# Mixture-of-experts results stored by slot and gathered per token in the next stage

### What is the reference?

```python
def _L0_ffn_ref(x, gate_w, gate_b, W1, b1, W2, b2):      # x: layernorm of [2500, 256]; E = 8 experts, H = 512
    probs = jax.nn.softmax(xf @ gate_w + gate_b, axis=-1)
    top2_vals, top2_idx = jax.lax.top_k(probs, 2)
    cw = zeros((N, 8)).at[arange(N)[:, None], top2_idx].add(top2_vals)
    # over the experts:
        h = jax.nn.gelu(xf @ w1 + bb1, approximate=False)
        y = h @ w2 + bb2
        acc = acc + we[:, None] * y
...
x = x + _L0_ffn_ref(_layernorm(x)[None], ...)[0]
xn = _layernorm(x, axis=-1)
x = x + _L1_gnn_ref(xn, edge_index, ...) + _L1_mix_ref(xn[None], ...)[0]
# the front of layer 1 computes from xn, per node: h = xn @ W (512), its two scores per head (h . a), and q, k, v
```

### What does the change do?

Expert results are no longer scaled and added by stores; each block is stored plainly at its slot in `y_table`. The front of layer 1 gathers, for each token, its two rows, multiplies them by their weights and adds them to `x`, which stays in SBUF. The slot table now holds tokens only and is made with float16 one-hots. Statistics are taken in groups of tiles inside the front's loop. The score weights are formed in the expert stage.

```diff
-            sp.dma_start(st.x_acc[0:NP, :]..., st.x[:, :]...).then_inc(x_kept, 16)
-            sp.dma_start(st.x_acc[NP:NP + P, :], st.x[:, 0:D]).then_inc(x_kept, 16)
...
-            for q in range(PART):      # PART = 4, ten chunks of pairs each
-                link.inc(dve.tensor_tensor(lo_hot[:, c, :], ..., ALU.is_equal))
-                link(dve.tensor_tensor(hi_hot[:, c, :], ..., ALU.is_equal))
-                link.inc(dve.tensor_tensor(hi_val[:, c, 0], hi_hot[:, c, :], ...token..., ALU.mult))
-                link(dve.tensor_tensor(hi_val[:, c, 1], hi_hot[:, c, :], ...weight..., ALU.mult))
-                dve.sem_inc(hot_ready, 1)
+            for c in range(NCH):       # NCH = 40; lo_hot, hi_val, iota_l, block_h are float16
+                dve.tensor_scalar(lo_hot[:, c], iota_l[:, :], lo[:, c:c + 1], None, ALU.is_equal)
+                last = dve.tensor_scalar(hi_val[:, c], block_h[:, :], hi[:, c:c + 1], named[:, c:c + 1], ALU.is_equal, ALU.mult)
+                if c % CP == CP - 1:   # CP = 4
+                    last.then_inc(hot_ready, 1)
...
-                last = pe.matmul(p_inv[:, 0:2 * NBM], lo_hot[:, c, :], hi_val[:, c, :, :]..., ...)
+                last = pe.matmul(p_inv[:, 0:NBM], lo_hot[:, c], hi_val[:, c], start=c == 0, stop=c == NCH - 1)
...  # moe0
-            def scatter(k):
-                pool.wait_ge(y_scaled, k + 1)
-                if k:
-                    pool.wait_ge(scattered, 16 * k)
-                pool.indirect_dma_start(st.x_acc, ...to_tok..., yo[:, k % RY], None, compute_op=ALU.add).then_inc(scattered, 16)
...
+            for k in range(NBM):
+                sp.wait_ge(y_taken, k + 1)
+                sp.dma_start(st.y_table[k * P:(k + 1) * P, :], yb[:, k % RY]).then_inc(y_stored[k % RY], 16)
...
-                dve.tensor_scalar(yo[:, k % RY], yb[:, k % RY], st.slot_w[:, k:k + 1], None, ALU.mult).then_inc(y_scaled, 1)
+            def score_weights(side, k):        # called after blocks 4, 8, 12 and 16
+                link(dve.tensor_tensor(wa_t..., st.w_h1[:, k]..., part, ALU.mult))
+                link(dve.tensor_reduce(st.w_a1[:, k, side * H:(side + 1) * H], wa_t..., AX, ALU.add))
...  # front1
+RB = 4
+GROUPS = [(0, 1), (1, 2), (2, 4), (4, 8), (8, 14), (14, 20)]
+FIRST = {lo: n for n, (lo, _) in enumerate(GROUPS) if n >= 2}
...
+            for t in range(T):                 # GpSimd
+                if t >= RB:
+                    pool.wait_ge(x_added, t - RB + 1)
+                for n in range(2):
+                    at = n * T + t
+                    pool.indirect_dma_start(back[:, t % RB, n], None, st.y_table, ...pair_slot[:, at:at + 1]...)
...
+            def measure(lo, hi):               # VectorE
+                for t in range(lo, hi):
+                    x = st.x[:, t * D:(t + 1) * D]
+                    dve.wait_ge(came_back[t % RB], 32 * (t // RB + 1))
+                    link(dve.scalar_tensor_tensor(out=x, in0=back[:, t % RB, 0], scalar=st.weight[:, 0, t:t + 1], in1=x, op0=ALU.mult, op1=ALU.add))
+                    link(dve.scalar_tensor_tensor(out=x, in0=back[:, t % RB, 1], scalar=st.weight[:, 1, t:t + 1], in1=x, op0=ALU.mult, op1=ALU.add))
+                    dve.sem_inc(x_added, 1)
+                    link.inc(dve.bn_stats(stats[:, t * 6:(t + 1) * 6], x))
+                ...                            # seven small operations: mean and variance of the group
+                dve.sem_inc(var_ready, 1)
...
+            for n in range(2):
+                measure(*GROUPS[n])
+                invert(n)                      # waits for ScalarE's root, then the reciprocal
+                norm(n)
             for t in range(T):
                 take(t)
+                starting = FIRST.get(t + 2)
+                if starting is not None:
+                    measure(*GROUPS[starting])
+                    invert(starting)
                 if t + 2 < T:
                     norm(t + 2)
                 features(t)
```

More of the change, by code:

```diff
@@ L1288, in route0 @@
         sel = sb("sel_m", [P, 2, T, NE])
-        weight = sb("weight_m", [P, 2, T])
+        weight = st.weight
         order = sb("order_m", [P, NE])
@@ L1295, in route0 @@
         block_n = sb("block_n_m", [P, NBM])
-        spare = sb("spare_m", [P, 1])
+        iota_l = sb("iota_l_m", [P, P], F16)
+        block_h = sb("block_h_m", [P, NBM], F16)
         tot = sb("tot_m", [P, NE, NCH])
@@ L1305, in route0 @@
         slot = sb("slot_m", [P, NCH])
-        slot_i = sb("slot_i_m", [P, NCH], I32)
+        slot_i = st.pair_slot
+        block_i = sb("block_i_m", [P, NCH], I32)
         part_i = sb("part_i_m", [P, NCH], I32)
@@ L1309, in route0 @@
         lo = sb("lo_m", [P, NCH])
[L1310 to L1314, removed]
+        lo_hot = sb("lo_hot_m", [P, NCH, P], F16)
+        hi_val = sb("hi_val_m", [P, NCH, NBM], F16)
         after = sb("after_m", [1, NBM, NE])
@@ L1325, in route0 @@
         consts = sem("consts_m")
-        x_kept = sem("x_kept")
         xn_kept = sem("xn_kept")
@@ L1340, in route0 @@
         block = ctx.enter_context(nc.Block())
-        NCONST = 8
-        PART = 4
-        CP = NCH // PART
+        NCONST = 9
+        CP = 4
         def load_experts(sp, experts):
@@ L1353, in _ @@
         def _(sp):
-            sp.dma_start(st.x_acc[0:NP, :].rearrange("(t p) d -> p t d", p=P),
-                         st.x[:, :].rearrange("p (t d) -> p t d", d=D)).then_inc(x_kept, 16)
-            sp.dma_start(st.x_acc[NP:NP + P, :], st.x[:, 0:D]).then_inc(x_kept, 16)
             load_experts(sp, range(NE // 2))
@@ L1364, in _ @@
             sp.dma_start(st.b2_all[:, :], io["L0_ffn_b2"].rearrange("e d -> (e d)").partition_broadcast(P)).then_inc(st.moe_w_in, 16)
-            sp.wait_ge(x_kept, 32)
             sp.wait_ge(xn_kept, 16 * (T // BT))
@@ L1371, in _ @@
                       allow_small_or_imprecise_dtypes=True).then_inc(consts, 1)
-            pool.iota(token[:, :, :], pattern=[[0, 2], [P, T]], base=1, channel_multiplier=1,
+            pool.iota(token[:, :, :], pattern=[[0, 2], [P, T]], base=-(NP // 2), channel_multiplier=1,
                       allow_small_or_imprecise_dtypes=True).then_inc(consts, 1)
@@ L1375, in _ @@
                       allow_small_or_imprecise_dtypes=True).then_inc(consts, 1)
-            pool.iota(spare[:, :], pattern=[[0, 1]], base=NP + 1, channel_multiplier=1,
+            pool.iota(iota_l[:, :], pattern=[[1, P]], base=0, channel_multiplier=0,
+                      allow_small_or_imprecise_dtypes=True).then_inc(consts, 1)
+            pool.iota(block_h[:, :], pattern=[[1, NBM]], base=0, channel_multiplier=0,
                       allow_small_or_imprecise_dtypes=True).then_inc(consts, 1)
@@ L1441, in _ @@
             link.inc(dve.tensor_scalar(part_i[:, :], slot_i[:, :], P - 1, None, ALU.bitwise_and))
-            link(dve.tensor_scalar(slot_i[:, :], slot_i[:, :], 7, None, ALU.logical_shift_right))
+            link(dve.tensor_scalar(block_i[:, :], slot_i[:, :], 7, None, ALU.logical_shift_right))
             link.inc(dve.tensor_copy(lo[:, :], part_i[:, :]))
-            link(dve.tensor_copy(hi[:, :], slot_i[:, :]))
-            for q in range(PART):
[L1446 to L1455, removed]
-                dve.sem_inc(hot_ready, 1)
+            link(dve.tensor_copy(hi[:, :], block_i[:, :]))
+            named = token[:, :, :].rearrange("p n t -> p (n t)")
+            for c in range(NCH):
[3 more added lines that the diff above has]
+                    last.then_inc(hot_ready, 1)
             link(dve.tensor_tensor(after[:, :, :], cum[0:1, :].unsqueeze(1).broadcast_to([1, NBM, NE]),
@@ L1462, in _ @@
             dve.wait_ge(inverted, 1)
[L1463 to L1467, removed]
+            link(dve.tensor_scalar(st.from_tok[:, :], p_inv[:, 0:NBM], float(NP // 2), None, ALU.add))
         @block.scalar
@@ L1513, in _ @@
                     pe.wait_ge(hot_ready, c // CP + 1)
-                last = pe.matmul(p_inv[:, 0:2 * NBM], lo_hot[:, c, :], hi_val[:, c, :, :].rearrange("p n b -> p (n b)"),
-                                 start=c == 0, stop=c == NCH - 1)
+                last = pe.matmul(p_inv[:, 0:NBM], lo_hot[:, c], hi_val[:, c], start=c == 0, stop=c == NCH - 1)
             last.then_inc(inverted, 1)
+HID1 = 64
+HF = H * HID1
 def moe0(nc, io, st):
     RX = 6
-    RY = 3
+    RY = 4
     with ExitStack() as ctx:
@@ L1529, in moe0 @@
         yb = sb("yb_g", [P, RY, D])
-        yo = sb("yo_g", [P, RY, D])
+        a_b = sb("a_b1", [P, H, 2 * HID1])
+        wa_t = sb("wa_t1", [P, HF])
         p_x = ps("p_xg", [P, 2, 512])
@@ L1543, in moe0 @@
         y_taken = sem("y_taken_g")
-        y_scaled = sem("y_scaled_g")
-        scattered = sem("scattered")
+        y_stored = [sem(f"y_stored{r}") for r in range(RY)]
+        wa_in = sem("wa_in")
+        wa = sem("wa")
         block = ctx.enter_context(nc.Block())
@@ L1554, in gather @@
```

(100 more changed lines are left out.)

### What does the profiler show before the change?

How to read it: one execution, slowest core, us unless ns; L and a number is a source line. 1 busy time by engine, 2 the same in 40 slices (tenths; PEclk the granted TensorE clock), 3 DMA queues, 4 the chain that set the end, 5 groups by cost and what they waited for, 6 DMA issues and landing times. The chain is left out here.

```text
span 2333.3 us, 31472 instructions
## 1 busy us (share of the span) xinstructions
PE 2060.0 (88%) x9471; PEld 1300.2 (56%) x9471; DVE 1366.5 (59%) x2817; ACT 733.9 (31%) x1960; POOL 1111.5 (48%) x1109
## 2 busy tenths in 40 slices
PE   8999959899898886899959688888887989999999
PEld 3455524444444455666636476666665855565565
DVE  7685557777778665333344498888887842112121
ACT  4322211212111221233312455555553333323322
POOL 5788867776666700355520377777774410000000
PEclk9999979999999995799979899999999999999999
DMA  4143333333333527233331488888886300000000
GB/s 131 44 123 115 107 102 102 103 103 94 93 95 90 93 19 255 39 57 60 50 102 51 148 250 239 241 238 242 240 238 131 111 1 0 10 10 0 10 9 8
DMA packets 123653, 242.14 MB, mean 104 GB/s; under 512 B 27767, under 2 KB 77950, under 8 KB 120798
## 3 DMA queue, kind: packets, MB, share of 16 engines
q0 software_dynamic: 61120, 160.41, 27.5%
q1 hardware_dynamic: 62366, 79.71, 10.6%
HBM read 196.43 MB, written 43.45 MB: 103 GB/s over the span
## 5 line engine op out<-in xcount | busy, mean ns | idle before, releaser
L2258 PE MATMUL p_ag<-rows_g,oh_g 128*128 128x260 f32 x1488 | 397.2, 407 | 76.9 <-issue 55.6
L2012 POOL DMA_INDIRECT rows_g<-g_table,row_src x372 | 352.8, 948 | 233.9 <-POOLq L97 120.9
L822 POOL DMA_INDIRECT rows<-h_table,row_rel x372 | 361.8, 973 | 151.9 <-issue 100.4
L2258 PEld LDWEIGHTS p_ag<-rows_g,oh_g 128*128 128x128 f32 x1488 | 256.4, 192 | 106.5 <-issue 81.3
L2624 DVE SCALAR_TENSOR_TENSOR x<-p_yf,cw_f,x 128x256 f32<-128x256 f32 (+1 forms) x160 | 66.4, 477 | 278.6 <-PE p_yf L2784 278.6
L1077 PE MATMUL p_agg<-rows,oh 128*128 128x256 f32 x744 | 196.1, 398 | 25.2 <-DVE x L873 25.1
L2120 DVE TENSOR_TENSOR rows_g<-rows_g,p_e 128x2048 f32<-128x2048 f32 x93 | 211.8, 2278 | 0.0
L348 POOL DMA_INDIRECT slot_table<-rec_f,idx x140 | 177.3, 1267 | 41.7 <-issue 41.7
L1077 PEld LDWEIGHTS p_agg<-rows,oh 128*128 128x128 f32 x744 | 132.3, 191 | 88.9 <-DVE x L873 42.2
L942 DVE TENSOR_TENSOR fT<-a_sb,p_sel 128x512 f32<-128x512 f32 x200 | 128.5, 684 | 76.2 <-ACT a_sb L1038 43.0
L2784 PE MATMUL p_yf<-f,h_f 128*128 128x256 f32 (+1 forms) x640 | 145.7, 381 | 0.8 <-ACT h_f L2676 0.8
(11 more groups left out here) (468 smaller groups left out, 3505.9 us busy)
## 6 DMA issues: line engine op xcount, KB each, us to landing
h_table<-h_out SPq DMA_DIRECT2D x20, 1024.0 KB, 4.4
where_g<-d_table SPq DMA_DIRECT2D x93, 128.0 KB, 4.3
w<-in_L_ffn_W SPq DMA_DIRECT2D x16, 512.0 KB, 9.0
rows<-h_table,row_rel POOLq DMA_INDIRECT x372, 2.8
rows_g<-g_table,row_src POOLq DMA_INDIRECT x372
g_table<-row SPq DMA_DIRECT2D x20, 260.0 KB, 2.0
f<-in_L_ffn_W SPq DMA_DIRECT2D x16, 256.0 KB, 6.4
xT_table<-xT SPq DMA_DIRECT2D x20, 128.0 KB, 1.7
```

What stands on the lines that cost most here:

```text
L822: pool.indirect_dma_start(rows[:, r, j], None, st.h_rows, bass.IndirectOffsetOnAxis(ap=st.row_rel[:, at:at + 1], axis=0)).then_inc(gathere ...
L2012: pool.indirect_dma_start(rows[:, r, j], None, st.g_table, bass.IndirectOffsetOnAxis(ap=st.row_src[:, at:at + 1], axis=0)).then_inc(gather ...
L2258: last = pe.matmul(p_a[:, k % NS, h, 0:HALF], oh[:, r, j], rows[:, r, j, h * HALF:(h + 1) * HALF], start=j % SUP == 0, stop=j % SUP == SUP ...
```

### How fast was the old version?

| | |
|---|---|
| median of 3 | 2339.45 us |
| profiled execution | 2335.1 us, span 2333.3 us, mean granted clock 0.958 |
| TensorE busy | 2060.0 us, 88% of the span |
| VectorE / ScalarE / GpSimd busy | 59% / 31% / 48% |
| routing, expert stage, front of layer 1 | about 870-946, 947-1184, 1186-1314 us of the span |
| adding stores, 47 | 1.58 us each on GpSimd, 82.1 us of idle time between them, waiting for the one before |
| gathers of single rows | 0.95 us each on GpSimd, 2.8 us from issue to landing |

### Did it help?

Change in run time: +0.19%.

The changed kernel takes 2344.48 us (median of 31 runs, 2338.29 to 2346.22) against 2339.15 us before (median of 31, 2333.86 to 2348.36). The ratio is 1.0019, with a 95% interval of 1.0012 to 1.0026: slower by about 0.2%. The profiled execution took 2345.79 us, with a span of 2344.0 us.

The account below looks back on a forecast made before the run. TensorE was taken to bound the kernel before and after. Routing -8, expert stage -3, between stages -10, front's sums +29 and clock +8 gave +16 us, taken as +9 since stops may hide: 2348 us, range 2330 to 2361.

Parts of the forecast that it names:

- two terms: Whole kernel: gains of 8 us in routing, 3 in expert stage, 10 between stages; losses of 29 and 8 in front.
- In the expert stage the adding stores are not what TensorE waits for; 3 us.: Expert stage: TensorE does not wait for the adding stores, so dropping them gains only 3 us.
- Between the stages 10 us earlier.: Last expert result to front's product of tile 1: tile 1 starts near 1198 instead of 1208.08, 10 us earlier.
- the forecast's own terms (2, 2, 4, 4, 1.5, 6 and 5 us): Between stages: store, new stage, two gathers, one tile's sum and statistics, turning, tile 0's half-clock products, group of two tiles.
- The routing 8 us shorter.: Routing: float16 slot-table matmuls hide behind VectorE's one-hots, so the table is ready some 8 us earlier.
- The front's chain has no slack, so sums ahead of the features stop TensorE: 29 us, and 8 more for the clock.: Front of layer 1: VectorE work beyond 0.6 us stops TensorE; groups cost 7 + 11 + 11 = 29 us, slower clock 8.
- Part of the stops may hide, so +9 rather than +16.: Whole kernel: terms sum to +16 us, but +9 is taken since part of TensorE's stops in the front may hide.
- The way to the other side: the stops cost 15 us and the clock holds, near 2331.: Front: strongest way to a faster kernel; groups overlap TensorE's queue, cost 15 us, clock holds, near 2331; faster had chance 0.22.

### Why the forecast of the time held and its sum did not

The forecast was 2348 us, slower by 0.4%; measured were 2344.48 us, slower by 0.19% (ratio 1.0019, 1.0012 to 1.0026). The direction came out, but the result lies within 0.3% of the time before, to which the forecast gave a chance of 0.27, against 0.51 for slower. And two terms were wrong in opposite ways: 39.0 us were gained where 21 were forecast, and 43.4 us were lost where 37 were. That the time fell so close to the forecast is luck.

**The main cause of the outcome.** The change gains 22.6 us in the expert stage, 11.3 us between the stages and 5.1 us in the routing, together 39.0, and gives 43.4 us back in the front of layer 1. There VectorE sums the gathered rows of 2, 4, 6 and 6 tiles in one go, ahead of the features for which TensorE's next product waits. TensorE stands for 3.90 us (counted between the stages, ahead of tile 1) and then for 6.49, 10.17 and 14.86 us, and takes 3.42 to 3.75 us after each stop for a product of 1.88 us. Of the 43.4 us, 31.5 are the three later stops, 7.0 the four products at half clock, and 3.2 four waits of 0.79 us in the tile after each stop; the last 1.7 us are not assigned. That this is the cause was shown by moving the sums of 12 of these 18 tiles behind the features, one tile per block: TensorE's waits fell from 33.8 to 15.5 us and the kernel from 2338.12 to 2318.47 us, with the block's period at 5.40 us. Another 4.7 us of the longest stop were GpSimd's clearing of an accumulator, shown by cutting the clearing in parts and sending them off later: 14.86 us became 10.13, and the front 4.1 us shorter.

**Step by step.**

- *In the expert stage the adding stores are not what TensorE waits for; 3 us.* This step failed: the stage became 22.6 us shorter. TensorE was busy for 46 to 47 of 50 us, and its own list of waits held 18.5 us in the whole stage, so it looked like the limit. But an engine that is released a little late in many blocks still shows as nearly always busy. The pace was GpSimd's: an adding store of 1.58 us, a gather of 0.98 us behind it in the same queue and the wait for the store to land, 4.5 us per block, against the 4.10 us that TensorE needs. A late store makes the gather of a later block late, and TensorE waits for its rows. The profile of before had said it: 47 stores, each waiting for the one before, with 82.1 us of such waits. The count of matmuls tells it too: in the two 50 us from 1000 us on there were 195 and 198 before and 220 and 219 after, 12% more, while the busy time rose by 7% (46.2 and 47.1 to 50.0). With two accumulators in turn, so that a store waits for the last but one, the kernel before fell from 2338.89 to 2308.79 us and its expert stage from 225.5 to 203.9 us, with all adding stores left in (the second accumulator was not read back).

- *Between the stages 10 us earlier.* Right in size: measured 11.3. But the forecast's own terms (2, 2, 4, 4, 1.5, 6 and 5 us) add up to 24.5 us, which puts tile 1 at 1194.5 and 13.6 us earlier, not near 1198; measured from the last result were 26.8 us. A store and a new stage took 1147.15 - 1143.31 = 3.8 us (estimated 4), the gathers until the first sum 5.4 (estimated 4).

- *The routing 8 us shorter.* Right in kind, too large: 5.1. The matmuls did go behind VectorE (0.34 us for four of them, then a wait of 1.13 us for VectorE), but the 80 small VectorE operations went off every 0.18 us on average, 14.6 us in all, 0.8 us more than the 13.8 us of the 16 wide ones before. What was saved is TensorE's tail behind them. How much of that is float16 and how much the halved table (47 columns in place of 94) no run separates.

- *The front's chain has no slack, so sums ahead of the features stop TensorE: 29 us, and 8 more for the clock.* The mechanism was right, the size short: 43.4 us in place of 37. A tile's two adds and statistics took 1.48 us, not 1.3: a fused add with both inputs in SBUF is 0.48 us, where the forecast took the 0.42 us of one that reads PSUM. The single stops of the groups of 4 and 6 tiles were put at 7 and 11 us and measured 6.49 and 10.17; the clock fell as assumed (7.0 us in four products, 8 forecast). What was missing is the 4.7 us that the last group stood behind the clearing, and that ScalarE reloads its table for the exponents after each root (1.28 us, right ahead of the exponents on which the features wait; TensorE waits 0.79 us in that tile).

- *Part of the stops may hide, so +9 rather than +16.* None hid. The cut was a hedge without a row behind it, and it came nearer to the measured time only because a gain of 22.6 us had been taken for 3.

- *The way to the other side: the stops cost 15 us and the clock holds, near 2331.* Its terms give 2339 - 21 + 15 = 2333. It did not come about: the clock was 0.78 and 0.54 in the two 10 us around the longest stop, and the stops in the loop were 31.5 us, with 3.90 before it.

### What carries over to other kernels?

A share of 93% does not make an engine the limit. Divide the stage by its blocks and compare that period with each engine's own work and waits per block: a queue whose work and whose waits for its own transfers fill the whole period, as GpSimd's 4.5 us did, sets the pace, however small the busiest engine's listed waits are. A queue that waits for the busiest engine instead, as GpSimd did for 79 of 100 us after the change, does not. When work moves from a queue to an engine that feeds the busiest one, place it behind what that engine hands over, in its idle time in each block, and not in front of it in batches: 1.48 us of sums per tile, for 12 tiles, cost the kernel 19.7 us ahead of the features and left the block at 5.40 us behind them.

### What did the runs show of the hardware?

A VectorE operation on six elements per partition (scalar form, SBUF to SBUF) took 5.03 us beside GpSimd's clearing of 8.78 us and ended with it, while fused adds of 256 elements, also from SBUF to SBUF, ran beside the same clearing at 0.48 us. With the clearing elsewhere it took 0.17 us. The trace of the kernel before has it too, where the same clearing ran beside the variance:

```profile
1186.38 8.77 POOL L1769 MEMSET acc<- 128x10400 f32 x1 [6.71 <-POOLq L97]
...
1193.61 0.20 DVE L109 TENSOR_TENSOR mean<-stats 128x20 f32<-128x20 f32 x1
...
1194.05 1.13 DVE L112 TENSOR_SCALAR mean<-mean 128x20 f32<-128x20 f32 x1
```

The clearing ends at 1195.15 and the operation at 1195.18. The Trainium skill, in "SBUF — State Buffer" under "Who interferes with whom", says that VectorE and GpSimd share a pair of ports as an exclusive lock, and that the scalar forms can enter a mode that needs it, while a VectorE operation with two SBUF inputs meets only a GpSimd operation that reads SBUF. By that rule the clearing, which only writes, should stop the one and not the other, and the trace agrees with both: 5.03 us and 0.48 us. One small fused operation with two SBUF inputs shows 4.89 us in the changed kernel; it stood behind the scalar form in VectorE's order, so it says nothing against this.

The adding stores were chained for a reason. The Trainium skill, in "DMA: Bandwidth & Descriptors" under "Rules for kernel authors", says that an accumulating DMA reads its destination and writes it later, so that another write to the same bytes in between is lost, and to wait for the earlier one's semaphore. No run here took that wait away on one accumulator; the run with two kept it within each.

TensorE's clock fell to its lower level of 1.2 GHz even around the short stops: after 3.90 us of waiting the next product took 3.61 us, after 6.49 us it took 3.75 us, where 1.88 us is the time at 2.4 GHz. After waits of 0.79 us and of 1.44 us (with the sums spread) it took 1.96 us; after 3.47 us, in that same run, 3.64 us.
